# Deformable sampling on one core: taps stored by place in block, one tap load of 75 partitions, V by block rows

## Chip, cores and metric

The kernel runs on one NeuronCore of a Trainium2 chip. The metric is the device time of one launch in microseconds. Five engines work side by side and meet only at semaphores: TensorE (PE, matmuls; PEld are its weight loads), VectorE (DVE), ScalarE (ACT), GpSimd (POOL) and SyncE (SP). DMAs are issued by SP, ACT and POOL, each into a queue of its own, and run on 16 DMA engines.

## The reference

One layer over x of shape (8, 256, 64, 64): a deformable convolution, a residual, then a mixture of eight expert networks. The change lies in the convolution, which after a normalisation of x over its channels works as follows:

```python
v = (xh @ vp_w.T + vp_b).reshape(n, h, w, c)              # values, padded by one
om = (depthwise3x3(x) + dw_b) @ om_w.T + om_b             # per pixel and group: 9 x 2 offsets, 9 masks
# per pixel, group of 32 channels (8 groups) and kernel point p (9 of them):
#   place = pixel + kernel point + offset
acc  = corner(y0, x0, wy0 * wx0) + corner(y0, x1, wy0 * wx1)
acc += corner(y1, x0, wy1 * wx0) + corner(y1, x1, wy1 * wx1)     # bilinear gather in v
out = einsum('nglpc,nglp->nglc', acc, mask)
x1 = x + out @ op_w.T + op_b                              # back to channels first
```

If no offset is larger than one pixel, every pixel reads v only within a window of 5 x 5 pixels around itself, so the gather is a sum over 25 weights per pixel and group, called taps here.

## The kernel before

`conv_features` (the feature stage) goes through the 8 images in 64 chunks of 8 image rows (512 pixels). Its steps for one chunk are spread over several turns of a software pipeline: SP loads X two turns ahead, PE and DVE normalise it, PE makes the values (DVE adds the bias into VS), DVE and PE do the depthwise convolution (line 435 is DVE's part), PE makes offsets and masks, and ACT, POOL and DVE build the tap weights K[pixel, group, 32 places for 25 taps]. PE transposes K with the identity matrix (lines 374 to 381, `tr_mm`) into rows of taps by columns of pixels, and ACT, DVE and POOL split each f32 tap weight into three bf16 parts (PARTS = 3), whose sum is the f32 number. SP stores the parts (`taps_t`, line 176), the values (`v_pad`, line 182: two DMAs per chunk, of even and odd rows, of 1 KB per pixel), the offsets (line 187), and issues the load of a later X (line 191), in this order in each turn. ACT issues the DMAs that write zeros into the padding of `v_pad`.

`deform` (the sampling stage) cuts each image into blocks of 6 x 8 pixels: NBY = 11 block rows of NBX = 8 blocks. A block with a border of 2 reads 10 x 12 = 120 pixels of V (Q = 120 partitions). Three block rows make a strip, four strips an image (the last has two). A unit is a strip and one half of the channels (4 groups), so there are 8 units per image, and 88 block rows over all. For every place in a block (48 of them) one matmul of line 773 multiplies a shifted selection matrix SEL (stationary) by the taps KT of that place in all blocks and groups of the unit (moving): the result is a column of A, the matrix that leads from the 120 pixels to that place. Four such matmuls fill a bank of psA, and there are four banks; ACT (line 667, even banks) and DVE (line 665, odd banks) copy them to A. Then 64 matmuls of line 790 per block row and half multiply V by A, copies bring them to D, and line 804 projects with op_w a strip later. DVE adds x and the bias (line 740), POOL loads and stores x (lines 633 and 641).

KT is loaded by ACT's queue, three DMAs per unit, one for each bf16 part, into 32 partitions each (96 in all, of which 7 in 32 hold no tap). V is loaded by SP's queue (line 606), ten DMAs per block row: one for each of the 10 rows of the window, each into 12 partitions for the 8 blocks, in pieces of 1 KB. SP may load strip s + 2 only when the last D matmul of strip s has ended (the wait before `load_values` in `image`), because V has two buffers. PE's order is written out by hand: D matmuls of a block row, then a share of the next unit's tap matmuls, then a projection. The moving operand of line 773 is

```python
KT[:, u % 2, :, py:py + BH * (nby - 1) + 1:BH, px::BW]     # groups, block rows, every 8th pixel of an image row
```

`resample` is the general gather for larger offsets. It stands behind a flag that the feature stage sets; with these inputs the flag skips its loops. Behind it come routing, the experts and the combination.

Of the kernel before, what the change touches and what calls it, by code (L numbers as in the profile page):

```python
# [22 lines left out]
P = 128  # L23
# [12 lines left out]
def conv_features(nc, x, dw_w, dw_b, om_w, om_b, vp_w, vp_b, ident_d, mean_d,  # L36
                  v_pad, om_raw, taps_t, routed_x, room, passed):
# [14 lines left out]
    WP = W + 2 * HALO  # L52
    VR = v_pad.shape[1]
# [6 lines left out]
    with ExitStack() as ctx:  # L60
# [9 lines left out]
        ident = sb("p1_ident", [P, P])  # L70
        mean_w = sb("mean_w", [P, P])
# [56 lines left out]
        CONSTS, ZEROS = 16 * 9, 11  # L128
# [31 lines left out]

        @block.sync
        def _(sp):
            sp.wait_ge(zeroed, 1)
            loads = [(ident[:], ident_d), (mean_w[:], mean_d),
# [30 lines left out]
            for k in range(2):  # L195
                sp.wait_ge(v_st[k], 16 * B * NCH)
                sp.wait_ge(ks_st[k], 8 * B * NCH)
                sp.wait_ge(om_st[k], 8 * B * NCH)

        @block.scalar  # L200
        def _(act):
# [14 lines left out]
            vflat = v_pad.rearrange("n y w c -> n (y w c)")  # L216
            side = WP * C
            top = HALO * side + HALO * C
            below = (VR - HALO - H) * side + HALO * C

            def fill(n, c):


                if c < 2:
                    at, size = ((0, top), (VR * side - below, below))[c]
                    act.dma_start(vflat[n, at:at + size].rearrange("(p z) -> p z", p=P), zero[:, :size // P]) \
                        .then_inc(fill_st, 16)
                elif c == 2:
                    sides = vflat[n, 3 * side - HALO * C:3 * side - HALO * C + (H - 1) * side].rearrange(
                        "(y z) -> y z", z=side)[:, :2 * HALO * C]  # L230
                    act.dma_start(sides, zero[:H - 1, :2 * HALO * C]).then_inc(fill_st, 16)
                elif c < 3 + fills:
                    act.dma_start(xz[n, c - 3], zero[:]).then_inc(fill_st, 16)

# [9 lines left out]
            def step(i, e, s):  # L244
# [19 lines left out]
                for n, c, q, par in stage(i, e, s, SPLIT):  # L264
                    act.wait_ge(tr_mm, q + 1)
                    reach(act, ks_st[c % 2], stores(n, c, 16))
# [22 lines left out]
            act.wait_ge(fill_st, 16 * B * (3 + fills))  # L289
# [39 lines left out]
        def _(pe):  # L329
# [22 lines left out]
            def step(i, e, s):  # L352
# [53 lines left out]
        def _(dve):  # L406
# [98 lines left out]
def deform(nc, x, op_w, op_b, select_d, v_pad, taps_t, x1, passed):  # L505
# [16 lines left out]
    TR = PARTS * TAPP  # L522
    XS = 4
    WP, VR = v_pad.shape[2], v_pad.shape[1]
# [7 lines left out]
    with ExitStack() as ctx:  # L532
# [33 lines left out]
        V_IMG = [16 * RH * sum(len(strips[s]) for s in range(k, NS, 2)) for k in range(2)]  # L566
        KT_IMG = 16 * PARTS * NU // 2
# [27 lines left out]
        def _(sp):  # L595
# [162 lines left out]
        def _(pe):  # L758
# [3 lines left out]
            def matrices(n, u, b):  # L762
# [3 lines left out]
                if b == 0:  # L766
                    pe.wait_ge(kt_in[u % 2], n * KT_IMG + 16 * PARTS * (u // 2 + 1))
                nby = blocks_at(u // KC, b)
                size = GH * nby * NBX
                for a in range(APOS):  # L770
# [3 lines left out]
                                            KT[:, u % 2, :, py:py + BH * (nby - 1) + 1:BH, px::BW],  # L774
# [3 lines left out]
            def outputs(n, s, h, i):  # L778
# [4 lines left out]
                if h == 0 and i == 0:  # L783
                    pe.wait_ge(v_in[s % 2], n * V_IMG[s % 2] + 16 * RH * sum(len(strips[k]) for k in range(s % 2, s + 1, 2)))
# [46 lines left out]
def resample(nc, x, op_w, op_b, ident_d, pix, geo, v_pad, om_raw, sampled, x1, flag):  # L831
# [6 lines left out]
    WP = v_pad.shape[2]  # L838
# [4 lines left out]
    values = v_pad.rearrange("n y w (g c) -> (n y w g) c", g=G)  # L843
    om_t = om_raw.rearrange("n t p o -> (n t) p o")
    with ExitStack() as ctx:
# [17 lines left out]
        ROW = sb("ROW", [P, PT])  # L863
# [973 lines left out]
```

## Time and profile before

| | us |
|---|---|
| median of three runs (lowest, highest) | 5051.45 (5048.54, 5057.24) |
| span of the profiled execution, first to last instruction | 5047.0 |
| feature stage, to about | 1365 |
| sampling stage, with its start | 1366 to 2480 |
| routing, experts, combination | 2480 to 5047 |

For the profiled execution the profile gives only its span; the runs' times lie 1.5 to 10.2 us above it. Over the span PE is busy 83%, DVE 55%, ACT 43%, POOL 26%; these are means over stages that have different limits, so shares are read by stage. PEclk is the TensorE clock that was granted, as a share of 2.4 GHz: 0.50 is the lower of its two levels, 1.2 GHz. The DMA share is the mean busy share of the 16 DMA engines.

### The profile page before, as it was taken

Reading aid. Unit: us, or ns where it says so; the run is one execution under the profiler, and the core shown is the slowest. Engines: PE = TensorE matmul, PEld = TensorE weight load, DVE = VectorE, ACT = ScalarE, POOL = GpSimd, SP = SyncE. Lnnn points to the kernel's source line nnn. Section 1 sums busy time; section 2 is a strip of 40 time slices with the busy share of each in tenths; the row PEclk is TensorE's granted clock in tenths of the full one; section 3 lists DMA queues with packets and bytes.
Section 4 is the critical chain, followed back from the end, with each engine's and each line's share of the span. In section 5 each row is a group of like instructions: output and inputs, shape, how many; then the busy total and the mean of one; then the engine's idle time right before and its main releaser. Section 6 shows DMA issues by size and latency. Waiting matters only on the chain. (4 is left out here: it accounts for less than half of the span.)

```text
span 5047.0 us, 96713 instructions
## 1 busy us (share of the span) xinstructions
PE 4180.2 (83%) x33202; PEld 3416.3 (68%) x33202; DVE 2782.1 (55%) x5709; ACT 2171.4 (43%) x3576; POOL 1306.8 (26%) x1237
## 2 busy tenths in 40 slices
PE   7898898986388888899877759999999999997323
PEld 5666666664256666666666649999999999996222
DVE  1799999998423333333366665555555555553222
ACT  1355555554212121121122236666666666665222
POOL 0255555555401111111155530000000000001565
PEclk7999999998666667766755559999999999998555
DMA  3455555552377777877544443434444444433777
GB/s 103 130 165 166 163 167 169 173 159 96 91 174 188 192 190 187 195 184 192 140 139 140 140 147 131 156 135 151 137 149 144 142 149 137 155 131 118 256 242 248
DMA packets 529746, 803.76 MB, mean 159 GB/s; under 512 B 51803, under 2 KB 381373, under 8 KB 524341
## 3 DMA queue, kind: packets, MB, share of 16 engines
q1 hardware_dynamic: 421764, 497.21, 33.6%
q0 software_dynamic: 54000, 171.49, 10.3%
q10 hardware_dynamic: 53696, 131.29, 9.0%
q8 instruction: 176, 2.88, 0.3%
q14 instruction: 110, 0.89, 0.1%
HBM read 502.35 MB, written 297.47 MB: 158 GB/s over the span
## 5 line engine op out<-in xcount | busy, mean ns | idle before, releaser
L1537 DVE TENSOR_TENSOR h_split<-HM,h_split 128x512 fp32r<-128x512 f32 x568 | 386.7, 691 | 482.7 <-ACT h_split L1502 482.7
L1440 PE MATMUL psY<-w_split,h_split 128*128 128x256 f32 x2272 | 633.8, 279 | 0.0
L1441 PE MATMUL psY<-w_split,h_split 128*128 128x256 f32 x2272 | 627.8, 276 | 0.0
L1442 PE MATMUL psY<-w_split,h_split 128*128 128x256 f32 x2272 | 627.5, 276 | 0.0
L1520 ACT ACTIVATE HM<-psH,b_sb 128x512 f32<-128x512 f32 x568 | 390.6, 688 | 534.8 <-PE psH L1442 534.8
L435 DVE SCALAR_TENSOR_TENSOR psF<-XL,dw_sb,psF 128x512 f32<-128x512 f32 x768 | 547.1, 747 | 14.7 <-PE psF L397 13.5
L773 PE MATMUL psA<-KT,SEL 96*128 96x96 bf16 (+2 forms) x3072 | 484.4, 325 | 10.4 <-DVE SEL L730 10.3
L665 DVE COPY A<-psA 120x384 f32<-120x384 f32 (+2 forms) x384 | 197.0, 513 | 495.0 <-PE psA L773 494.6
L1427 POOL DMA_DIRECT2D ye<-Y x71 | 54.1, 762 | 1565.7 <-DVE Y L1564 1520.9
L1440 PE MATMUL psH<-x_split,w_split 128*128 128x512 f32 x1136 | 442.4, 389 | 8.2 <-DVE w_split L1537 8.2
L1442 PE MATMUL psH<-x_split,w_split 128*128 128x512 f32 x1136 | 448.5, 395 | 0.0
L1441 PE MATMUL psH<-x_split,w_split 128*128 128x512 f32 x1136 | 446.3, 393 | 0.0
L1441 PEld LDWEIGHTS psY<-w_split,h_split 128*128 128x128 f32 x2272 | 426.8, 188 | 0.0
L1440 PEld LDWEIGHTS psY<-w_split,h_split 128*128 128x128 f32 x2272 | 426.7, 188 | 0.0
L1442 PEld LDWEIGHTS psY<-w_split,h_split 128*128 128x128 f32 x2272 | 426.5, 188 | 0.0
L773 PEld LDWEIGHTS psA<-KT,SEL 96*128 96x128 bf16 x3072 | 333.8, 119 | 115.6 <-DMA opb_sb<-in_op_b 10.6
L397 PE MATMUL psF<-XL,dw_diag 128*128 128x512 f32 x512 | 287.1, 713 | 147.1 <-DVE F L435 140.4
L667 ACT ACTIVATE A<-psA 120x384 f32<-120x384 f32 (+2 forms) x384 | 174.5, 455 | 517.7 <-PE psA L773 516.7
L320 POOL TENSOR_TENSOR RM<-MTX,TENT 128x864 f32<-128x864 f32 (+1 forms) x192 | 372.1, 1968 | 0.0
L1686 PE MATMUL p_psT<-p_ident,YG 128*128 128x128 f32 x512 | 126.0, 427 | 278.1 <-DVEq L1730 278.1
L1502 ACT ACTIVATE h_split<-HM 128x512 fp32r<-128x512 f32 x568 | 345.5, 621 | 0.0
L1537 DVE TENSOR_TENSOR w_split<-w_sb,w_split 128x2048 fp32r<-128x2048 f32 x142 | 319.1, 2289 | 44.1 <-ACT w_split L1508 44.1
(177 smaller groups left out, 8086.8 us busy)
## 6 DMA issues: line engine op xcount, KB each, us to landing
w_sb<-in_w SPq DMA_DIRECT2D x142, 1024.0 KB, 8.2
V<-v_pad SPq DMA_DIRECT2D x880, 96.0 KB
taps_t<-KB SPq DMA_DIRECT2D x64, 768.0 KB, 3.7
KT<-taps_t ACTq DMA_DIRECT2D x144, 288.0 KB, 7.6
xe<-zero ACTq DMA_DIRECT2D x40, 1024.0 KB
p_XR<-xe SPq DMA_DIRECT2D x71, 512.0 KB, 4.7
ye<-Y POOLq DMA_DIRECT2D x71, 512.0 KB, 4.4
X<-in_x SPq DMA_DIRECT2D x64, 512.0 KB, 5.1
```

The costliest lines, as they stand in the source:

```text
L320: nc.gpsimd.tensor_tensor(RM[:, k, :, first:], mtx, ty[:, :, first:], ALU.mult).then_inc(rm_done, 1)
L397: last = nc.tensor.matmul(psF[:, h], dw_diag[:, k, h], XL[:, par, h, RC * c + t // 3:RC * c + t // 3 + RC, t % 3:t % 3 + W], start=(k == 0 ...
L435: nc.vector.scalar_tensor_tensor(out, src, dw_sb[:, h, t:t + 1], acc, ALU.mult, ALU.add) \
L665: nc.vector.tensor_copy(dst, src).then_inc(a_out[1], 1)
L667: nc.scalar.activation(dst, src, ACT.Copy).then_inc(a_out[0], 1)
L773: last = nc.tensor.matmul(psA[:, b % 4, a * size:(a + 1) * size], SEL[:, at:at + P], KT[:, u % 2, :, py:py + BH * (nby - 1) + 1:BH, px::BW ...
L1440: nc.tensor.matmul(out, a[0], b[0], start=start, stop=False)
L1441: nc.tensor.matmul(out, a[0], b[1], start=False, stop=False)
L1442: return nc.tensor.matmul(out, a[1], b[0], start=False, stop=stop)
L1502: nc.scalar.activation(HS[:, 0, m], HM[:, m % HB], ACT.Copy).then_inc(h_high, 1)
L1520: nc.scalar.activation(HM[:, m % HB], psH[:, m % 2], ACT.Relu, bias=B1[:, s, m:m + 1]) \
L1537: return nc.vector.tensor_tensor(part, whole, high, ALU.subtract)
```

## The change

The taps are stored with the pixels of each image row in another order: first all pixels that are the first column of their block, then all second columns, and so on. This comes from the transposing matmul, which uses a permutation matrix (`turn`) in place of the identity. The moving operand of line 773 then takes 8 neighbouring pixels of KT. The three parts of a tap lie side by side in `taps_t`, so that the 25 taps with their parts are 75 rows, loaded by one DMA into 75 partitions; SEL has 75 rows. The tap store becomes two DMAs, one per half. V is stored by block rows with the border already in it: `v_blk[image, block row, column, row of 10, channel]`. An image row that lies in two block rows is stored in both; the 120 pixels of a block then have one step in memory, and a block row is loaded by one DMA. The padding of zeros is written by five DMAs per image in place of three. `resample` computes its addresses for the new layout.

```diff
+        def value_rows(c):
+
+            parts = []
+            for r in range(2):
+                rows = [HALO + RC * c + 2 * t + r for t in range(NT)]
+                for by in range(NBY):
+                    held = [t for t in range(NT) if 0 <= rows[t] - BH * by < RH]
+                    if held:
+                        parts.append((r, by, held[0], len(held), rows[held[0]] - BH * by))
+            return parts
...
-                    sp.dma_start(taps_t[n, :, :, N * c:N * (c + 1)].rearrange("r p w -> p r w"),
-                                 KB[:, c % 2].rearrange("p r h w -> p (r h) w")).then_inc(ks_st[c % 2], 16)
+                    for h in range(KC):
+                        sp.dma_start(taps_t[n, h, :, :, N * c:N * (c + 1)], KB[:, c % 2, :, h]).then_inc(ks_st[c % 2], 16)
                 for n, c, q, par in stage(i, e, s, VALUE):
                     sp.wait_ge(v_ready, q + 1)
-                    for r in range(2):
-                        y = HALO + RC * c + r
-                        sp.dma_start(
-                            v_pad[n, y:y + 2 * NT - 1:2, HALO:HALO + W, :].rearrange("t w c -> w t c"),
-                            VS[W * r:W * (r + 1), c % 2]).then_inc(v_st[c % 2], 16)
+                    for r, by, t, k, at in value_rows(c):
+                        sp.dma_start(v_blk[n, by, HALO:HALO + W, at:at + 2 * k - 1:2, :],
+                                     VS[W * r:W * (r + 1), c % 2, t:t + k]).then_inc(v_st[c % 2], 16)
...
+                pads = []
+                if c == 0:
+                    pads = [(vflat[n, :ends].rearrange("(p z) -> p z", z=edges), zero[:ends // edges, :edges]),
+                            (v_blk[n, 0, HALO:HALO + W, :HALO, :].rearrange("x r c -> x (r c)"), zero[:W, :HALO * C])]
+                elif c == 1:
+                    low = HALO + H - BH * (NBY - 1)
+                    pads = [(vflat[n, NBY * side - ends:].rearrange("(p z) -> p z", z=edges), zero[:ends // edges, :edges]),
+                            (v_blk[n, NBY - 1, HALO:HALO + W, low:, :].rearrange("x r c -> x (r c)"),
+                             zero[:W, :(RH - low) * C])]
                 elif c == 2:
-                    sides = vflat[n, 3 * side - HALO * C:3 * side - HALO * C + (H - 1) * side].rearrange(
-                        "(y z) -> y z", z=side)[:, :2 * HALO * C]
-                    act.dma_start(sides, zero[:H - 1, :2 * HALO * C]).then_inc(fill_st, 16)
+                    between = vflat[n, side - ends:side - ends + (NBY - 1) * side].rearrange(
+                        "(b z) -> b z", z=side)[:, :2 * ends].rearrange("b (k z) -> b k z", z=ZB)
+                    pads = [(between, zero[:NBY - 1].unsqueeze(1).broadcast_to([NBY - 1, 2 * ends // ZB, ZB]))]
...
-                                K[:, c % 2, G * t + 4 * h:G * t + 4 * h + 4].rearrange("p g u -> p (g u)"), ident[:])
+                                K[:, c % 2, G * t + 4 * h:G * t + 4 * h + 4].rearrange("p g u -> p (g u)"), turn_sb[:])
...
-                        reach(dve, v_st[c % 2], stores(n, c, 32))
+                        reach(dve, v_st[c % 2], value_stores(n, c))
...
-    TR = PARTS * TAPP
+    TR = PARTS * TAPS
...
-                    for r in range(RH):
-                        corner = v_pad[n, BH * by + r, 0, 0:1]
-                        src = bass.AP(corner.tensor, corner.offset, [[C, RW], [BW * C, NBX], [1, C]])
-                        sp.dma_start(V[r:r + RH * (RW - 1) + 1:RH, s % 2, NBX * i:NBX * (i + 1)], src) \
-                            .then_inc(v_in[s % 2], 16)
+                    corner = v_blk[n, by, 0, 0, 0:1]
+                    src = bass.AP(corner.tensor, corner.offset, [[C, Q], [BW * RH * C, NBX], [1, C]])
+                    sp.dma_start(V[:, s % 2, NBX * i:NBX * (i + 1)], src).then_inc(v_in[s % 2], 16)
...
-            parts = taps_t.rearrange("n (r h) (g p) w -> n r h p g w", r=PARTS, g=GH)
+            parts = taps_t.rearrange("n h (g p) r w -> n h (p r) g w", g=GH)
 
             def load_taps(n, u):
                 s, h = divmod(u, KC)
                 c0 = NM * strips[s][0]
                 size = W * sum(height(by) for by in strips[s])
-                for r in range(PARTS):
-                    act.dma_start(KT[TAPP * r:TAPP * (r + 1), u % 2].rearrange("p g y w -> p g (y w)")[:, :, :size],
-                                  parts[n, r, h, :, :, c0:c0 + size]).then_inc(kt_in[u % 2], 16)
+                act.dma_start(KT[:, u % 2].rearrange("p g y w -> p g (y w)")[:, :, :size],
+                              parts[n, h, :TR, :, c0:c0 + size]).then_inc(kt_in[u % 2], 16)
...
-                                            KT[:, u % 2, :, py:py + BH * (nby - 1) + 1:BH, px::BW],
+                                            KT[:, u % 2, :, py:py + BH * (nby - 1) + 1:BH, NBX * px:NBX * (px + 1)],
...
-    for g in range(P // TAPP):
-        for tap in range(TAPS):
-            select[TAPP * g + tap, last + tap % 5 * RH + tap // 5] = 1
+    for tap in range(TAPS):
+        select[PARTS * tap:PARTS * (tap + 1), last + tap % 5 * RH + tap // 5] = 1
+    turn = np.zeros((P, P))
+    turn[p, p // W * W + p % BW * (W // BW) + p % W // BW] = 1
```

## Rows read from the trace of the kernel before

**Rows 1.** Busy time by stage: us, busy us (instructions) of each engine, PEclk, DMA share, GB/s.
```profile
800.00:1200.00 400.00, 348.62 (x1617) 257.21 (x1617) 378.88 (x668) 204.26 (x339) 211.91 (x132) 0.95 0.50 158
...
1366.00:1407.00 41.00, 8.29 (x49) 5.87 (x49) 4.17 (x10) 2.94 (x6) 3.13 (x4) 0.50 0.90 191
1407.00:2480.00 1073.00, 969.03 (x14992) 677.87 (x14992) 346.91 (x642) 214.41 (x466) 124.87 (x172) 0.71 0.75 185
```

**Rows 2.** Groups by line: count, busy us, mean ns, idle before and releaser.
```profile
L773 PE MATMUL psA<-KT,SEL 96*128 96x96 bf16 (+2 forms) x3072 | 484.4, 325 | 10.4 <-DVE SEL L730 10.3
...
L665 DVE COPY A<-psA 120x384 f32<-120x384 f32 (+2 forms) x384 | 197.0, 513 | 495.0 <-PE psA L773 494.6
...
L667 ACT ACTIVATE A<-psA 120x384 f32<-120x384 f32 (+2 forms) x384 | 174.5, 455 | 517.7 <-PE psA L773 516.7
```

**Rows 3.** Timeline of PE from 1485: start us, length us, group of matmuls.
```profile
1485.80 2.82 PE L773 MATMUL psA<-KT,SEL 96*128 96x96 bf16 x16
1488.44 2.76 PE L804 MATMUL psP<-D,op_sb 128*128 128x384 f32 x8
...
1491.95 1.97 PE L773 MATMUL psA<-KT,SEL 96*128 96x64 bf16 x16
1493.85 0.89 PE L790 MATMUL psD<-A,V 120*32 120x48 f32 x64
...
1497.39 1.11 PE L773 MATMUL psA<-KT,SEL 96*128 96x32 bf16 x16
```

**Rows 4.** Timeline of PE at the first D matmuls of images one and two.
```profile
1407.00 1.51 PE L790 MATMUL psD<-A,V 120*32 120x48 f32 x64 [22.38 <-DMA V<-v_pad]
...
1541.04 1.51 PE L790 MATMUL psD<-A,V 120*32 120x48 f32 x64 [7.49 <-DMA V<-v_pad]
1542.48 2.82 PE L773 MATMUL psA<-KT,SEL 96*128 96x96 bf16 x16
```

**Rows 5.** Busy time in four short stretches, columns as in Rows 1.
```profile
1390.00:1405.00 15.00, 0.00 (x0) 0.00 (x0) 0.00 (x0) 0.00 (x0) 0.00 (x0) 0.50 0.87 184
...
1480.00:1490.00 10.00, 10.00 (x108) 6.59 (x107) 3.83 (x8) 2.45 (x5) 2.91 (x4) 1.00 0.72 211
...
1540.00:1550.00 10.00, 8.96 (x189) 6.97 (x193) 2.69 (x5) 2.45 (x5) 2.17 (x3) 0.50 0.96 253
...
3500.00:3530.00 30.00, 30.00 (x204) 27.36 (x203) 16.96 (x18) 21.97 (x31) 0.97 (x2) 1.00 0.52 184
```

**Rows 6.** Timeline of PE in the expert stage.
```profile
3504.96 0.28 PE L1442 MATMUL psY<-w_split,h_split 128*128 128x256 f32 x1
3505.08 0.28 PE L1440 MATMUL psY<-w_split,h_split 128*128 128x256 f32 x1
```

**Rows 7.** Waits of the sampling stage, 1365 to 2480: us, times, longest.
```profile
PE psD L790 <- DMA V<-v_pad: 73.0, 11, 22.4
```

**Rows 8.** DMA issues: count, KB each, median us to landing.
```profile
V<-v_pad SPq DMA_DIRECT2D x880, 96.0 KB
...
KT<-taps_t ACTq DMA_DIRECT2D x144, 288.0 KB, 7.6
...
XR<-in_x POOLq DMA_DIRECT2D x80, 384.0 KB, 8.3
```

**Rows 9.** Line 606, the V load: issue ns min, median, max; first and last start.
```profile
L606 SPq DMA_DIRECT2D V<-v_pad x880: 781/793/2296, 1369.0 to 2436.6; - x176
```

**Rows 10.** Waits of SP from 1500 to 2340: us, times, longest.
```profile
SPq L616 <- PE psD L790: 163.1, 18, 15.5
```

**Rows 11.** Timeline of one chunk in the feature stage.
```profile
625.30 1.43 SPq L182 DMA_DIRECT2D v_pad<-VS  x2
...
627.88 0.83 SPq L191 DMA_DIRECT2D X<-in_x  x1
...
638.77 1.45 PE L370 MATMUL psM<-X,mean_w 128*128 128x512 f32 x3
```

**Rows 12.** Line 191, the X load.
```profile
DMA to landing us min/median/max: 3.8/5.1/7.9
```

More of the change, by code:

```diff
@@ L51, in conv_features @@
     TK = 3 * PT
-    WP = W + 2 * HALO
-    VR = v_pad.shape[1]
+    NBY, WP = v_blk.shape[1], v_blk.shape[2]
     ZB = 2048
@@ L159, in stores, with value_stores @@
             return n * (each * NCH // 2) + each * (c // 2)
+        def value_rows(c):
[7 more added lines that the diff above has]
+            return parts
+        def value_stores(n, c):
+            before = [16 * len(value_rows(k)) for k in range(c % 2, NCH, 2)]
+            return n * sum(before) + sum(before[:c // 2])
         @block.sync
@@ L215, in _ @@
                 "b f (p z) -> b f p z", p=P)
[L216 to L219, printed above, removed]
-            def fill(n, c):
[L224 to L227, printed above, removed]
+            vflat = v_blk.rearrange("n b x r c -> n (b x r c)")
+            column = RH * C
+            side = WP * column
+            ends = HALO * column
+            edges = 512
+            PADS = 5
+            def fill(n, c):
+                pads = []
[7 more added lines that the diff above has]
+                             zero[:W, :(RH - low) * C])]
                 elif c == 2:
-                    sides = vflat[n, 3 * side - HALO * C:3 * side - HALO * C + (H - 1) * side].rearrange(
-                        "(y z) -> y z", z=side)[:, :2 * HALO * C]
-                    act.dma_start(sides, zero[:H - 1, :2 * HALO * C]).then_inc(fill_st, 16)
+                    between = vflat[n, side - ends:side - ends + (NBY - 1) * side].rearrange(
+                        "(b z) -> b z", z=side)[:, :2 * ends].rearrange("b (k z) -> b k z", z=ZB)
+                    pads = [(between, zero[:NBY - 1].unsqueeze(1).broadcast_to([NBY - 1, 2 * ends // ZB, ZB]))]
                 elif c < 3 + fills:
                     act.dma_start(xz[n, c - 3], zero[:]).then_inc(fill_st, 16)
+                for dst, src in pads:
+                    act.dma_start(dst, src).then_inc(fill_st, 16)
             def offsets(i, e, s, r):
@@ L288, in _ @@
             stream(act, step)
-            act.wait_ge(fill_st, 16 * B * (3 + fills))
+            act.wait_ge(fill_st, 16 * B * (PADS + fills))
         @block.gpsimd
@@ L564, in deform @@
         block = ctx.enter_context(nc.Block())
-        V_IMG = [16 * RH * sum(len(strips[s]) for s in range(k, NS, 2)) for k in range(2)]
-        KT_IMG = 16 * PARTS * NU // 2
+        V_IMG = [16 * sum(len(strips[s]) for s in range(k, NS, 2)) for k in range(2)]
+        KT_IMG = 16 * NU // 2
         A_IMG = NU * AB
@@ L783, in outputs @@
                 if h == 0 and i == 0:
-                    pe.wait_ge(v_in[s % 2], n * V_IMG[s % 2] + 16 * RH * sum(len(strips[k]) for k in range(s % 2, s + 1, 2)))
+                    pe.wait_ge(v_in[s % 2], n * V_IMG[s % 2] + 16 * sum(len(strips[k]) for k in range(s % 2, s + 1, 2)))
                 pe.wait_ge(d_out[r % 2], n * (ROWS // 2) + (r // 2 if r >= 2 else 0))
@@ L828, in _, with resample @@
             images(pe, image)
-def resample(nc, x, op_w, op_b, ident_d, pix, geo, v_pad, om_raw, sampled, x1, flag):
+def resample(nc, x, op_w, op_b, ident_d, pix, geo, v_blk, om_raw, sampled, x1, flag):
     B, C, HW = x.shape
@@ L837, in resample @@
     TI = HW // P
-    WP = v_pad.shape[2]
+    NBY, WP = v_blk.shape[1], v_blk.shape[2]
     CG = C // G
@@ L1745, in metaformer_layer @@
     OM = om_w.shape[1]
-    rows = BH * -(-H // BH) + 2 * HALO
     assert CAP % TM == 0 and T % TM == 0
@@ L1770, in metaformer_layer @@
         wgt = sb("wgt", [P, T // P])
[L1771 to L1772 removed]
+        conv_features(nc, x, dw_w, dw_b, om_w, om_b, vp_w, vp_b, cst["ident"], cst["mean"], cst["turn"],
+                      v_blk, om_raw, taps_t, xe[0:E * CAP], room, passed)
         all_partitions(nc, cst["ident"], room[:, 0:1], near[:], ALU.add, 0.0, ALU.is_le, "near")
[L1774 to L1775 removed]
+        deform(nc, x, op_w, op_b, cst["select"], v_blk, taps_t, x1, passed)
+        resample(nc, x, op_w, op_b, cst["ident"], cst["pix"], cst["geo"], v_blk, om_raw, sampled, x1, near[:])
         route(nc, x1, gate_w, gate_b, cst, xe, CAP, NJ, tables, yrow, wgt, passed)
@@ L1797, in constants @@
     tile, g = np.arange(T // P)[:, None], np.arange(G)[None]
-    rows = BH * -(-H // BH) + 2 * HALO
     per = H * W // P
-    geo = np.stack([P // W * (tile % per) + 0 * g, tile // per * rows * (W + 2 * HALO) * G + g], -1)
+    geo = np.stack([P // W * (tile % per) + 0 * g, tile // per * -(-H // BH) * (W + 2 * HALO) * RH * G + g], -1)
     made = {
-        "ident": np.eye(P), "mean": np.full((P, P), 1 / C), "select": select, "pix": pix,
+        "ident": np.eye(P), "mean": np.full((P, P), 1 / C), "select": select, "turn": turn, "pix": pix,
         "geo": geo.reshape(-1, 2), "tri": np.triu(np.ones((P, P)), 1), "own": E * cap + np.arange(T // P)[None] * P + p[:, None],
```

46 lines of the change are left out of this document (26 added, 20 removed).

## Prediction

> **What bounds the kernel now.** I read the busy shares by stage first, because a share of the whole span mixes stages with different limits. [rows 1] gives three stretches. In the feature stage (800 to 1200 us) DVE is busy 378.88 of 400 us: it is the bound, and DMA share is 0.50. In the sampling stage (1407 to 2480, after a start of 41 us) PE is busy 969 of 1073 us at a mean granted clock of 0.71, and DMA share is 0.75 at 185 GB/s. What follows (routing, experts, combining) is not touched. So what counts is the sampling stage and the feature stage's cover.
>
> Inside the sampling stage I went by PE lines. The tap matmul of line 773 has the largest single share: 484.4 us busy for 3072 matmuls [rows 2]. The timeline shows what it costs apiece. Sixteen of them with 96 columns take 2.82 us, with 64 columns 1.97, with 32 columns 1.11 [rows 3]. A step of 32 columns costs 0.85 us for 16, or 53 ns each: 1.66 to 1.68 ns per column and next to nothing fixed. And they take the same 2.82 us while the granted clock is 1.00 (2.4 GHz, the ten us from 1480) and while it is 0.50 (1.2 GHz, from 1540) [rows 3 to 5]. The array's clock does not set this price. Where a moving operand lies unbroken, in the expert matmuls at clock 1.00, 256 columns follow each other in 0.11 us [rows 5, 6], 0.45 ns per column, each with its own weight load. Line 773 reads every eighth bf16 element of KT, 16 bytes apart. I take the reading of KT as the price.
>
> The second view is the waits. PE waits 73.0 us for V in 11 places, 22.4 of it at the start [rows 7], 7.49 where the second image begins [rows 4]. V comes by 880 DMAs of 96 KB, each issued in at least 0.78 us [rows 8, 9]; of the 840 us from 1500 SP waits only 163 us for PE [rows 10], so for the rest it is occupied with V. Thus V's queue would bind soon if PE alone became faster.
>
> **Part by part.**
>
> *Taps by place in block.* The transposing matmul gets a permutation in place of the identity: the same count and shape, nothing in time. At line 773 the eight elements of a row are now neighbours, 16 bytes in a run. Per image there are 18 sets of 16 with 96 columns, 4 with 64, 2 with 32: 288, 64 and 32 matmuls, 3072 in all as in [rows 2]. Before, by the steps (16 x 96 columns: 2.64 us to the start of what follows, 64 columns: 1.90 [rows 3]): 18 x 2.65 + 4 x 1.90 + 2 x 1.0 = 57 us per image. After, from below: PE has been seen to take a pair of weight load and matmul in 1.11/16 = 69 ns at most, some 58 without the last one's latency, and nothing shows a smaller time: 384 x 58 ns = 22 us. At 1.2 GHz 96 contiguous columns would need about 80 ns (0.45 ns doubled is 0.9, so 80 to 86): 288 x 0.083 + 96 x 0.058 = 29 us. With both clocks mixed as now, 26 us. So **31 us per image** go (28 to 35); the upper bound of the cost is the price of now, a saving of zero, if the step is not the cause. I take 31, since the row with unbroken columns is the nearest like operation. If the saving is whole, the copies of A come next: 12 per unit alternate between ACT (455 ns) and DVE (513 ns) [rows 2], 4 banks in 1.0 to 1.1 us of copying against 0.93 to 1.3 of matmuls, and the D matmuls and projections between give them room. A longer wait at each of 64 unit ends, up to 0.5 us, is 4 us per image at most.
>
> The Trainium skill speaks of just this read: "Advanced Engine Details and Errata", section "SBUF Cachelines", says that SBUF lines are 16 bytes and that a read wants at least two hits per line for full rate. Reads 16 bytes apart never hit a line twice; the new run of eight bf16 fills one. By that rule the sum would be the one above; the price of now agrees (1.7 against 0.45 ns per column).
>
> *One tap load of 75 partitions.* Three DMAs on ACT's queue become one, 7 dead partitions of every 32 are no longer moved: 96 x 4 x 2304 bytes become 75 x 4 x 2304, 0.885 to 0.691 MB per full unit. Per image 6.3 to 4.9 MB. ACT's issue time falls; ACT is 20% busy here, worth nothing.
>
> *V by block rows.* Ten loads of 96 KB per block become one of 960 KB: 110 issues per image become 11. The bytes stay, 10.8 MB per image, in pieces of 1 KB as before. What a large issue costs SP no row shows; at worst it is as long as the ten it replaces, at least 7.8 us, and that is still less than the nearly 12 us that a block takes now. What stays is the transfer. Per image: V 10.8, taps 4.9, XR in and out 4.2 each (384 KB blocks [rows 8]) = 24.1 MB against 25.5. The stage moves 185 GB/s at share 0.75 [rows 1], so 247 at full share: **98 us per image**. Bounds: 184 GB/s at 0.87, with V almost alone, gives 211 and 114 us; 253 at 0.96 gives 264 and 91 us [rows 5].
>
> By the Trainium skill ("DMA: Bandwidth & Descriptors", section on why a DMA increments its semaphore by 16) a copy runs on the largest number of engines, up to 16, that divides the outer sizes: V's 12 partitions would use 12 engines, 120 use 15; taps fall from 16 (32 partitions) to 15 (75). By it the busiest engine carries 10.8/12 + 6.3/16 + 8.4/16 = 1.82 MB per image before and 10.8/15 + 4.9/15 + 8.4/16 = 1.57 after; at 185/(0.75 x 16) = 15.4 GB/s per engine that is an estimated floor of 102 us in place of 98. The share of 0.87 with V almost alone fits 12 engines and a rest only roughly.
>
> *The start.* The first V strip lands after 38 us (1369.0 to 1407.0) [rows 4, 9]. Then the first strip of V (2.95 MB) shares the engines with two units of taps (1.38) and four loads of XR (1.57): 5.9 MB at 247 GB/s take 24 us, 26 with the landing. So 12 us are saved (0 to 15).
>
> *Storing V by block rows.* Rows in the halo of two blocks are stored twice: 104 row stores per image for 64, 33.5 to 54.5 MB over the feature stage, and 40 DMAs per image for 16, four to six per chunk at 0.7 us (two take 1.43 [rows 11]). Tap stores become two per chunk (one more issue, under 0.7 us), the fills get two more issues per image on ACT. What is queued behind them on SP: the OM store and the load of X. X is issued at 627.88, 2.6 us after V's stores, lands 5.1 us later (7.9 at most), and its first user starts at 638.77 [rows 11, 12]. It would be issued 2 to 3 us later and stand behind 0.4 MB more, 2 us at 247 GB/s: it lands at about 638 in place of 633, just in time; after that PE has idle time, as DVE is the bound. I count nothing (0 to +15 us). DMA there rises from 0.50 to about 0.6. The extra constant of 64 KB delays the start by one issue, under 1 us. The fallback sampler with its seven more DVE steps is skipped by its flag (before, it only loads its constants).
>
> **Sum.** An image takes 1073/8 = 134 us. PE's chain: 134 - 31 - 6 (V waits, 50.6/8) = 97. DMA's chain: 98. Two chains of one length do not overlap perfectly: strips have three blocks but the last has two, V of strip s+2 may only start when strip s has ended, and round the stage of V the XR and tap loads share the engines. I add a tenth: **107 us**, 27 less, 8 x 27 = 216, and 12 at the start: 228 us. The span is 5047.0, so 4819; the median of the runs is 4.4 over the span: **about 4825 us**.
>
> **Rivals.**
> - *The column price stays* (the tap matmul is slow for another reason, such as its 2-byte operand). For it: the trace holds no unbroken bf16 read of size to compare. Against it: that the price ignores the clock, which speaks for memory. Then PE's chain is 128 us and DMA is hidden: 50 + 12 us go, 4990.
> - *Transfers become the bound harder than I count*: PE gives up its 31 us, but V at the lower rate (211 GB/s) takes 114 us per image and with the uneven strips some 120: 8 x 14 + 10 = 122 less, 4930. For it: the share of 0.96 in the ten us from 1540. Against: no more issues of 96 KB, and fewer bytes.
> - *PE wins alone*: transfers hide entirely, 97 us per image: 308 less, 4743.
> - *Slower*: SP in the feature stage. V's stores scatter 1 KB pieces 10 KB apart, 22 MB more; if they hold up X behind them on SP's queue past DVE's need, each of 64 chunks gets longer. It eats the gain of 228 us from 3.6 us per chunk on; at 5 us the time is 5047 + 320 - 228, near 5140. Against it: the wait must first use up the 5 us between X's landing and its use, and then PE's idle time.
>
> **How the numbers follow.** Forecast 55%, transfers harder 17%, PE alone 13%, column price stays 11%, slower 4%. The range 4740 to 4955 takes in the first three, with the bounds of 97 and 122 us per image. A measurement here can tell 0.2%, 10 us. Faster: all but the last case and a small part of the second and fourth, 93%; within 0.2%, 3%; slower 4%.
>
> **What would show it.** In the new trace 16 tap matmuls should take 0.95 to 1.4 us, and longer at clock 0.50 than at 1.00 with 96 columns; if they still take 2.8, the reading of KT was not the price. PE's waits for V should lie at strip starts, with DMA share at 0.85 or more; if it stays at 0.75 and PE waits little, PE alone won. Line 435's chunks should keep their period; if PE's line 370 waits for X, the stores were not hidden. The first D matmul should start some 26 us after the first V issue. The forecast is wrong if the stage from its first D matmul takes more than 960 or less than 780 us.

## The result and the profile after

The changed kernel takes 4934.44 us (median of four runs, 4926.93 to 4940.16), the kernel before beside it 5054.34: a ratio of 0.9763, 95% interval 0.9742 to 0.9783. It is faster by 2.4%, inside the forecast range, 109 us above the forecast itself and 4 us above the rival in which transfers bind harder. That rival's time came, but its mechanism did not.

Busy time by stage of the kernel after, columns as in [rows 1] (the sampling stage from its first D matmul to its end):

```profile
800.00:1200.00 400.00, 347.56 (x1621) 257.48 (x1620) 380.07 (x670) 206.47 (x340) 212.00 (x132) 0.95 0.61 178
1366.00:1402.00 36.00, 4.53 (x57) 4.06 (x61) 4.17 (x10) 2.95 (x6) 3.13 (x4) 0.50 0.89 203
1402.00:2356.00 954.00, 708.93 (x14969) 524.24 (x14965) 331.94 (x635) 201.01 (x466) 121.29 (x168) 0.72 0.82 195
```

The kernel before, with the same 14969 matmuls of PE in the 1061 us from 1407, had 962 us of them busy and 99 idle. Now 709 us are busy and 245 idle, of 954. PE got back 253 us of work and spent 146 more standing still; the balance, 107 us, is nearly the whole gain. One image takes 119 us in place of 133.

The tap matmul by shape (as in [rows 2]), and PE's waits with the engine or transfer that ended them (us, times, longest), kernel after:

```profile
L792 PE MATMUL psA<-KT,SEL 75*128 75x96 bf16 x2256 | 177.2, 255 | 3.6 <-issue 2.9 <-ACT A L687 0.2
```

```profile
PE psD L809 <- issue: 212.5, 78, 7.5
...
PE psD L809 <- DVE A L685: 18.9, 21, 1.0
PE psD L809 <- DMA V<-v_blk: 18.5, 1, 18.5
```

V is waited for once, at the start. Of [rows 7]'s 73.0 us nothing else is left, yet PE waits far longer than before, and for "issue": the profile shows no semaphore that came last. (Before, the line of that name had 33.0 us in 25 places.) The timeline of PE in the second image says where:

```profile
1525.06 1.51 PE L809 MATMUL psD<-A,V 120*32 120x48 f32 x64 [6.77 <-issue]
1526.50 1.46 PE L792 MATMUL psA<-KT,SEL 75*128 75x96 bf16 x16
1527.89 1.17 PE L809 MATMUL psD<-A,V 120*32 120x48 f32 x43
1532.34 0.70 PE L809 MATMUL psD<-A,V 120*32 120x48 f32 x21 [3.28 <-issue]
...
1540.92 1.34 PE L809 MATMUL psD<-A,V 120*32 120x48 f32 x54
1544.54 0.48 PE L809 MATMUL psD<-A,V 120*32 120x48 f32 x10 [2.28 <-issue]
...
1557.60 0.80 PE L809 MATMUL psD<-A,V 120*32 120x48 f32 x56
1560.03 0.29 PE L809 MATMUL psD<-A,V 120*32 120x48 f32 x8 [1.63 <-issue]
1560.25 0.85 PE L792 MATMUL psA<-KT,SEL 75*128 75x96 bf16 x16
```

PE stops after 43 of 64 matmuls, after 54, after 56. Line 809's matmuls of one group have no wait between them, so PE waits for no data there; what is left is the instruction itself. Between the first and second of these stops lie 251 pairs of weight load and matmul, between the second and third 250; over the stage the distances are near 125 or 250. The DMA view of the stage (1402 to 2356) counts a queue of its own for instructions (packets, MB, share of 16 engines):

```profile
q8 instruction: 125, 2.05, 0.9%
```

125 packets of 16.4 KB for 14969 pairs: 120 pairs each. So PE's stream is brought in by DMA packet by packet. I call the stops inside a group *supply stalls*. Counting those of 0.25 us and more: 25.7 us in 13 places before, 167.8 in 69 after. That they are waits for packets can be read from the trace, which has the start and the length of every packet: in all 69 places PE goes on 1.2 to 1.65 us after a packet of this queue has landed (1.57, 1.45 and 1.43 us at the three stops above), though a packet comes only every 7.3 us in the median. In the kernel before it is the same in all 13 places (1.4 to 1.7 us). A packet is under way for 1.1 us in the median, before for 1.3. So it does not move more slowly; it starts late.

A second kind of stop stands at the first D matmul of images two to seven (6.77 us above, 43.6 us in all six places). There PE goes on 1.8 us after a packet has landed. PE's loop runs over the first seven images and so jumps back six times; image eight is written out behind the loop, and PE runs into it without a stop:

```profile
2255.49 0.89 PE L809 MATMUL psD<-A,V 120*32 120x48 f32 x64
```

### The profile page after: what moved, and what is told of

Same layout as the page of the kernel before. It is cut to its first block and busy times, and to the rows that moved or that the text cites. A ratio compares the mean times of both kernels' runs of the same rounds, so it can differ in the third digit from the quotient of the medians.

```text
span 4938.4 us, 94984 instructions
## 1 busy us (share of the span) xinstructions
PE 3926.6 (80%) x33202; PEld 3267.4 (66%) x33202; DVE 2771.8 (56%) x5709; ACT 2161.3 (44%) x3576; POOL 1307.7 (26%) x1237
## 5 line engine op out<-in xcount | busy, mean ns | idle before, releaser
L809 PE MATMUL psD<-A,V 120*32 120x48 f32 (+1 forms) x11264 | 231.0, 244 | 256.7 <-issue 212.5
L809 PEld LDWEIGHTS psD<-A,V 120*32 120x32 f32 x11264 | 191.6, 138 | 322.2 <-issue 304.7
## 6 DMA issues: line engine op xcount, KB each, us to landing
V<-v_blk SPq DMA_DIRECT2D x88, 960.0 KB, 15.7
```

What stands on the lines that cost most here:

```text
L809: last = nc.tensor.matmul(psD[CG * g:CG * (g + 1), r % 2, NPOS * bx:NPOS * bx + size], V[:, s % 2, k, P * h + CG * g:P * h + CG * (g + 1)] ...
```

## Experiments

All times are medians, ratios are to the kernel before on the same chip, with 95% intervals.

**e1: V in ten DMAs per block row again** (from the new layout; kernel after otherwise).
```diff
-                    src = bass.AP(corner.tensor, corner.offset, [[C, Q], [BW * RH * C, NBX], [1, C]])
-                    sp.dma_start(V[:, s % 2, NBX * i:NBX * (i + 1)], src).then_inc(v_in[s % 2], 16)
+                    for r in range(RH):
+                        corner = v_blk[n, by, 0, r, 0:1]
+                        src = bass.AP(corner.tensor, corner.offset, [[RH * C, RW], [BW * RH * C, NBX], [1, C]])
+                        sp.dma_start(V[r:r + RH * (RW - 1) + 1:RH, s % 2, NBX * i:NBX * (i + 1)], src) \
+                            .then_inc(v_in[s % 2], 16)
```


> The changed kernel with V loaded by ten DMAs per block row again (12 partitions each), from the new block-row layout. Theory A (in the changed kernel PE's idle time inside groups of D matmuls, 168 us in 69 places, is PE's instruction supply, held up while the large V loads fill the DMA engines): the loads come at SP's pace of 0.8 to 1 us, so these stalls fall below 70 us; but SP's issuing binds again (110 issues per image), with waits for V at the strips' starts; about 4930. Theory B (the lost gain is V landing late, instruction supply plays no part): the stalls inside groups stay as they are and V waits grow, 4960 or more. Theory C (PE simply outruns its instruction supply whatever the DMAs do): stalls inside stay near 168 us.

Measured: 4924.29, 0.9733 [0.9696, 0.977], not to be told from the kernel after. But the waits changed places:
```profile
PE psD L811 <- DMA V<-v_blk: 176.6, 21, 21.1
PE psD L811 <- issue: 101.8, 42, 5.0
```
Drawn out over more time, V is late at 21 of the 32 strips, and the supply stalls are fewer (100.7 us in 39 places, where theory A had them below 70). One load of 960 KB brings V in time, with more supply stalls. Both cost the same.

**e2: the order of the taps alone** (kernel before, with `turn` in the transpose and the contiguous slice of KT; V and tap loads as before).
```diff
-                                K[...].rearrange("p g u -> p (g u)"), ident[:])
+                                K[...].rearrange("p g u -> p (g u)"), turn_sb[:])
-                                            KT[:, u % 2, :, py:..., px::BW],
+                                            KT[:, u % 2, :, py:..., NBX * px:NBX * (px + 1)],
```


> The kernel before with the tap order alone changed (permuting transpose, eight neighbouring elements read by the tap matmul); V and the tap loads as before. By the step of the prediction the tap matmuls give up 31 us per image on PE (16 of them in 0.85 to 1.46 us). A: V's queue with its ten loads per block row binds at 110 to 120 us per image, stalls inside D groups stay below 70 us; 4930 to 4980. B: the same time, but the waits are all for V. C: stalls inside rise to some 170 us because PE is as fast as in the changed kernel, 4940.

Measured: 4939.46, 0.9769 [0.9731, 0.9807]: the whole gain of the change, from this part alone. The stage, columns as in [rows 1], and the wait for V:
```profile
1403.80:2357.00 953.20, 629.76 (x14969) 468.13 (x14970) 327.08 (x636) 196.81 (x466) 121.82 (x168) 0.79 0.86 207
```
```profile
PE psD L791 <- DMA V<-v_pad: 200.8, 24, 26.3
```
Supply stalls are 113.5 us besides. The stage is as long as that of the kernel after, but made up otherwise: PE stands still for 323 us in place of 245, and the same number of matmuls keeps it busy for 630 us in place of 709, at a granted clock of 0.79 in place of 0.72.

**e3: all but the order of the taps** (kernel after, with the identity and the slice `px::BW`).
```diff
-                                K[...].rearrange("p g u -> p (g u)"), turn_sb[:])
+                                K[...].rearrange("p g u -> p (g u)"), ident[:])
-                                            KT[:, u % 2, :, py:..., NBX * px:NBX * (px + 1)],
+                                            KT[:, u % 2, :, py:..., px::BW],
```


> The changed kernel with the old tap order (identity transpose, every eighth element read by the tap matmul); V and tap loads as changed. All theories: 16 tap matmuls take 2.82 us again. A: V's bursts still hold up instructions, so stalls inside D groups stay over 80 us, and the time is 5010 to 5050. B: no waits for V, PE's chain of 128 us per image, 4990. C: stalls inside fall to 30 us, as PE is slow again, 4990.

Measured: 5081.3, 1.0048 [1.003, 1.0066]. The other two parts of the change, by themselves, make the kernel slower by half a per cent, more than any of the three theories had:
```profile
PE psD L809 <- issue: 105.7, 54, 7.5
PE psD L809 <- DVE A L685: 17.8, 21, 1.0
PE psD L809 <- DMA V<-v_blk: 15.3, 1, 15.3
```
The waits for V of [rows 7] are gone as forecast, 58 us; "issue" has grown by 73, from 33.0. Of the growth, 44 us are the six stops at the images' starts, and 28 are supply stalls: 54.0 us in 34 places, under the 80 of theory A and above the 30 of theory C. Against the kernel after, which differs from e3 in the order of the taps alone and has 167.8 us, this shows that supply stalls grow with PE's pace as well.

**e4: V paced** (kernel after; a block row of V is loaded as soon as the block row in its slot has been used, with a semaphore per slot, not three at a time when the strip ends).
```diff
-                        sp.wait_ge(d_mm, n * ROWS + rows_through(KC * s + KC - 1))
-                        load_values(n + (s + 2) // NS, (s + 2) % NS)
+                        for i in range(len(strips[(s + 2) % NS])):
+                            sp.wait_ge(d_mm, n * ROWS + row_at(s, KC - 1, min(i, len(strips[s]) - 1)) + 1)
+                            load_block(n + (s + 2) // NS, (s + 2) % NS, i)
```


> The changed kernel, but SP loads each block row of V as soon as the block row before it in the same place has been used (not when the whole strip has), and PE waits for each block row of V by itself. Same DMAs, same bytes, less of a burst. A: both V's waits (47 us at strip starts) and the stalls inside D groups (168 us) shrink, the latter to 100 or less: 4850 to 4890. B: V's waits go, 4885, stalls inside as before. C: the same 4885, stalls inside unchanged or more.

Measured: 4893.0, 0.967 [0.9636, 0.9704]. The first D matmul starts at 1389.5, 12 us earlier, since it waits for one block row and not three. Supply stalls are 166.1 us, as before the edit: spreading the loads within a strip does not help them. The stage is 29 us shorter, and that is not less standing still: PE is busy for 675 us in place of 709, at a granted clock of 0.74.

**f1: V loaded for the first two strips only** (kernel after; later strips multiply by old V).
```diff
-                        load_values(n + (s + 2) // NS, (s + 2) % NS)
...
-                    pe.wait_ge(v_in[s % 2], n * V_IMG[s % 2] + 16 * sum(len(strips[k]) for k in range(s % 2, s + 1, 2)))
+                    pe.wait_ge(v_in[s % 2], 16 * STRIP)
```


> The changed kernel with V loaded for the first two strips only and never again (later strips are computed from old values); everything else as changed, so the sampling stage moves 13.3 MB per image in place of 24.1. Theory T (the engines that carry V's pieces are full, and PE waits for them in two forms, for V and for instructions): stalls inside D groups fall below 40 us, the waits at strip starts go, and an image takes PE's own 90 to 97 us: 4740 to 4770. Theory C (PE outruns its instruction supply whatever the DMAs do): stalls inside stay near 168 us, only the waits at strip starts go: 4890.

Measured: 4742.83, 0.9389 [0.9358, 0.9421]. The stage, columns as in [rows 1], and PE's waits:
```profile
1403.30:2162.60 759.30, 630.60 (x14969) 472.72 (x14969) 328.73 (x635) 197.27 (x466) 121.24 (x168) 0.80 0.50 139
```
```profile
PE psD L808 <- issue: 99.2, 40, 5.1
```
Supply stalls halve, to 80.8 us in 33 places; theory T had them below 40. The six stops at the images' starts fall from 43.6 to 17.7 us. PE's own work also shrinks by 78 us, at a granted clock of 0.80 in place of 0.72; so of the 195 us by which the stage is shorter, 78 are not standing still.

**f2: the same loads at the same moments, into a buffer that nobody reads** (kernel after; PE multiplies by the V of the first strip, so it cannot wait for V after the start; SP also waits until the loads before have landed).
```diff
-                        load_values(n + (s + 2) // NS, (s + 2) % NS)
...
+                        load_values(n + (s + 2) // NS, (s + 2) % NS, 1)
...
-                                                V[:, s % 2, k, P * h + CG * g:P * h + CG * (g + 1)],
+                                                V[:, 0, k, P * h + CG * g:P * h + CG * (g + 1)],
```


> The changed kernel with the same loads of V at the same moments, but into a buffer that no matmul reads (the D matmuls always read the first strip); so PE can't wait for V after the start. Theory I (instructions held up by the loads are the main loss): stalls inside D groups stay at 150 us or more and the time falls only by the 47 us of waits at strip starts, to 4880 to 4900. Theory D (V's landing is what PE waits for, the stalls inside are a detail): the time falls towards 4800.

Measured: 4946.05, 0.9788 [0.9758, 0.9817]: the time of the kernel after, with all its stalls:
```profile
PE psD L812 <- issue: 209.4, 73, 8.2
...
PE psD L812 <- DMA V<-v_blk: 19.6, 1, 19.6
```
Supply stalls are 161.3 us in 66 places. With f1 this settles it: it is not V's data that PE lacks. V's traffic delays something else, and by the packets' times in the traces that is PE's instructions. The stops at the starts of images also stay (47.4 us in six places), so they are not waits for V either; theory I had taken them for that, and so its time of 4880 to 4900 did not come.

**f3: e4 with five loads of 24 partitions per block row.**
```diff
+                for q in range(0, Q, 24):
+                    src = bass.AP(corner.tensor, corner.offset + q * C, [[C, 24], [BW * RH * C, NBX], [1, C]])
+                    sp.dma_start(V[q:q + 24, s % 2, NBX * i:NBX * (i + 1)], src).then_inc(v_in[s % 2][i], 16)
```


> The paced kernel (each block row of V loaded as soon as its place is free, waited for by itself; 4893) with each block row in five loads of 24 partitions in place of one of 120. If a fetch of instructions is served better beside smaller loads (as in the run with ten loads, 101 us inside D groups against 168), stalls inside fall to 110 or less and the time to 4850 to 4870, SP's issuing (55 per image) being no bound. If only the bytes in flight matter, as theory T has it, the time stays within 15 us of 4893.

Measured: 4891.85, 0.9685 [0.9653, 0.9716], as e4. The time does not depend on the size of one DMA, and supply stalls do not fall (188.2 us). But the stops at the images' starts do, from 43.9 us in e4 to 18.5; the second image:
```profile
1515.46 0.89 PE L815 MATMUL psD<-A,V 120*32 120x48 f32 x64 [3.23 <-issue]
```
In the six places the packet starts at most 0.7 us after PE has stopped, with a DMA share of 0.91 to 0.97 in the four that I read; in e4 and in the kernel after it starts 3.6 to 4.7 us after, in f1 at most 0.3. So the bytes in flight alone do not say how late a packet starts.

**f4: V in runs of 8 KB** (kernel after; the same bytes from addresses that lie together, so V's values are others).
```diff
-                    corner = v_blk[n, by, 0, 0, 0:1]
-                    src = bass.AP(corner.tensor, corner.offset, [[C, Q], [BW * RH * C, NBX], [1, C]])
+                    corner = v_blk[n, min(by, NBY - 2), 0, 0, 0:1]
+                    src = bass.AP(corner.tensor, corner.offset, [[NBX * C, Q], [C, NBX], [1, C]])
```


> The changed kernel with V's loads of the same number and bytes, but each partition's 8 KB read as one run of memory in place of eight runs of 1 KB (the values are then not the right ones). T in the form that the pieces of 1 KB set the rate: a load lands in 8 to 10 us in place of 15.7, the DMA share falls, waits and stalls shrink by half or more: 4800 to 4850. If bytes alone set the rate: within 15 us of 4934.

Measured: 4899.29, 0.9693 [0.9665, 0.972]: 35 us less. A load lands in 12.5 us in place of 15.7, and supply stalls fall only to 148.0 us. In the profiled execution the stage is 27 us shorter, and 20 of them are PE's work at a granted clock of 0.75. So small pieces are a part of the price, and most of the stalls stay without them.

**g1: e4 with PE's loop over the images written out.**
```diff
-            images(pe, image)
+            for n in range(B):
+                image(n, n == B - 1)
```


> The kernel of e4_paced with one edit: TensorE's loop over the images in the sampling stage is written out eight times, so that its instruction stream is straight from the first image to the last; the other engines keep their loops. What is open: at each image's first D matmul TensorE stands some 7 us with no semaphore outstanding (7 times, 48 us in e4_paced), and it stood there too where no V was awaited (f2_unread). Theory L (the jump back at the loop's end makes the instruction queue fetch from the top again, and that fetch waits behind data in flight): the idle at the images' starts falls from 48 us to under 12, and the time from 4893 to 4840-4860; the stalls inside groups of D matmuls stay at 150-190 us. Rival (those 7 us are a wait for data or for a copy of A which the profile does not name, or are the same supply stall as inside the groups, which falls there by chance): the idle stays at 40-55 us, 4880-4905.

Measured: 4861.53, 0.9614 [0.9599, 0.9628], the fastest that loads all of V. The start of the second image:
```profile
1506.58 4.59 PE L828 MATMUL psP<-D,op_sb 128*128 128x384 f32 x16
1511.10 0.89 PE L814 MATMUL psD<-A,V 120*32 120x48 f32 x64
1511.92 0.85 PE L797 MATMUL psA<-KT,SEL 75*128 75x96 bf16 x16
1512.70 0.89 PE L814 MATMUL psD<-A,V 120*32 120x48 f32 x64
1513.52 0.26 PE L797 MATMUL psA<-KT,SEL 75*128 75x96 bf16 x2
1518.24 1.30 PE L797 MATMUL psA<-KT,SEL 75*128 75x96 bf16 x14 [4.46 <-issue]
```
PE runs into every image without a stop and comes, in this one, to a supply stall 3 us later, inside a group of tap matmuls. All of the 43.9 us of e4 (six places, not the seven and 48 us of the expectation) are gone from the images' starts, but most of them return as supply stalls at the tap matmuls ("issue" there: 37.9 us in 13 places, 4.5 in one place in e4). In sum PE stands still 13 us less (237 in place of 250) and is busy 17 us less (658 in place of 675, at a granted clock of 0.75 in place of 0.74). The DMA view of this kernel's stage (1393 to 2288) counts seven instruction packets less than that of the kernel after, as many as the loop had passes, and 127 pairs to a packet:
```profile
q8 instruction: 118, 1.93, 1.0%
```
The jump back was the cause of the stops at the images' starts: they stand where PE jumps back, not at image eight, and go with the jump. That the packet of the loop's head is not asked for before the jump is the likely reading; no run shows when a packet is asked for.

**g2: e4 with tap loads, x loads and x1 stores on SP's queue too,** each at the same point of the work.
```diff
-                act.dma_start(KT[:, u % 2].rearrange("p g y w -> p g (y w)")[:, :, :size], ...)
+                sp.dma_start(KT[:, u % 2].rearrange("p g y w -> p g (y w)")[:, :, :size], ...)
...
-                    pool.dma_start(XR[:, k, :, :W * height(by)], columns(x, n, by)).then_inc(xr_in[k], 16)
+                sp.dma_start(XR[:, k, :, :W * height(by)], columns(x, n, by)).then_inc(xr_in[k], 16)
```


> The kernel of e4_paced with one edit: the tap loads (ScalarE's queue) and the x loads and x1 stores (GpSimd's queue) are issued by SyncE too, each at the same point of the work, so that all data of the sampling stage go through one queue instead of three; bytes and sizes are unchanged. Theory R (the DMA engines take turns between queues, so the instruction queue's turn comes once in four with three data queues and once in two with one): stalls inside the groups of D matmuls fall from 166 us to 70-110, and the time from 4893 to 4800-4850. Theory B (what delays TensorE's instructions is how many data bytes are in flight at the moment of the fetch, whatever queue they are in): stalls stay at 150-190 us and the time at 4880-4910. Rival on the slower side (one queue is first in, first out: the tap and x loads stand behind a 96 KB block row of V, and a wait for one slot holds back what is behind it): KT and x waits appear in front of the psA matmuls and the residual, 4910-4990.

Measured: 4919.68, 0.9721 [0.9702, 0.9739], slower than e4. "issue" has not moved (210.4 us in e4), and a wait for taps has come:
```profile
PE psD L826 <- issue: 215.3, 80, 8.8
PE psA L809 <- DMA KT<-taps_t: 49.1, 12, 13.4
```
Supply stalls are 163.6 us, where theory R had 70 to 110: fewer data queues do not help them. The wait for taps is the one that the rival on the slower side named, taps behind V in one queue (a block row of V is 960 KB).

**g3: g1 and g2 together.**


> Both edits, g1_unrolled and g2_one_queue. The two act at different places (images' starts; inside the groups), so by L and R their gains add: 4750-4810. By L and B: 4840-4870. If g2_one_queue turns out slower by its queue's order, this stands as much above g1_unrolled as g2_one_queue above e4_paced.

Measured: 4909.63, 0.9705 [0.9685, 0.9725], 48 us above g1: one queue costs more than the loop gives.

**h1: the kernel before with PE's loop written out.**
```diff
-            images(pe, image)
+            for n in range(B):
+                image(n, n == B - 1)
```


> The kernel before with the one edit of g1_unrolled: TensorE's loop over the images in the sampling stage is written out. Of the 50.6 us of waits for V behind the start, 45.5 stand at the first D matmuls of images two to eight, and the prediction took all of it for late V. Theory L (those 45.5 us are the jump back at the loop's end; the trace names V because a V load landed last): the seven waits shrink to under 1.5 us each, and the time falls by 25 to 45 us to 5015-5035 (not always all of it, since V's queue then has less time in hand). Rival V (V was late there, as predicted): the seven waits keep 5 to 7.5 us each and the time is 5050-5066.

Measured: 5049.21, 0.9979 [0.9968, 0.999], 0.2% less. The waits at the starts of images stay:
```profile
1817.15 1.51 PE L790 MATMUL psD<-A,V 120*32 120x48 f32 x64 [8.74 <-DMA V<-v_pad]
```
In the kernel before V really was late there (47.5 us over the seven places, 45.5 with the loop), also at image eight, which no jump precedes (7.5 us with the loop). What the jump cost there lay behind V's wait.

## Why the prediction came out as it did

*The tap matmuls* (-31 us per image): right. PE's busy time fell by 253 us, 32 per image. Sixteen with 96 columns take 0.85 us at a granted clock of 1.00 and 1.46 at 0.50; they took 2.82 at either level [rows 3, 4]. Now they depend on the clock, and both values lie just outside the band of 0.95 to 1.4 that I named. e2 and e3 show that this one part is all the gain. I took the mix of the two clocks as it was, and in the kernel after it was (0.72, before 0.70). It need not have been: in e2 and f1, at 0.79 and 0.80, the same number of matmuls took 79 us less, ten per image. The Trainium skill ("Advanced Engine Details and Errata", section "SBUF Cachelines") asks for two hits in a line of 16 bytes; the traces agree: 2.82 us with one hit, 1.46 or 0.85 with eight (e2 too, with 96 partitions as before).

*V waits* (-6 us per image): the waits went, the time did not. 54.5 us of waiting for V left the list and the jump back at the images' starts, which V had covered, took its place (43.6 us after; g1, h1). I named what is late next as the copies of A: waits for them grew only from 14.8 us for DVE to 18.9, and from 0.4 for ACT to 6.9. That PE could be late behind a jump was in no view that I read, since V's wait ended last there.

*Transfers* (98 us per image, "two chains" and a tenth on top: 107): this is the step that failed. The tenth is 10 us; 22 came. I treated DMA as a chain beside PE's, which costs nothing while it is the shorter one. PE did not wait for data at all after the start: with the share at 0.82, no transfer of V or taps ended a wait. But the transfers lengthened PE's own chain, by late instructions: (167.8 - 25.7)/8 = 18 us per image. The sum closes: 97 for PE's chain, 18 for supply stalls, and 43.6 us at the starts of images, 5 for each of the eight, give 120, and 119 was measured. The bytes and the full rate of 247 GB/s were about right (195/0.82 = 238). The rival "transfers bind harder" gave 120 us per image and 4930 by another mechanism, V's lower rate; its time is right by accident. Its mark would have been waits for V at each strip and a share over 0.85, as I wrote; e1 has those waits (176.6 us), the kernel after does not. The Trainium skill's count of engines ("DMA: Bandwidth & Descriptors", section on why a DMA increments its semaphore by 16) had made 102 us of the 98; no run here tells the two apart.

*The start* (-12 us): the first V issue to the first D matmul took 30.5 us (1371.3 to 1401.8), 7.5 less and not 12; 26 had been forecast.

*The feature stage* (0 to +15): right at the low end. The first V issue moved from 1369.0 to 1371.3. DMA share rose from 0.50 to 0.61 as forecast, DVE stayed the bound (380.07 of 400 us).

*One tap load, one V load:* SP's occupation ended as forecast (its issue is 0.42 us in the median; it now waits 735 of the 840 us from 1500 for PE, 163 before [rows 10]). It bought nothing: e1 and e2, without it, take the time of the kernel after, and e3, with it alone, is slower than the kernel before.

What stays open: why PE's work differs between kernels with the same number of matmuls. It is 709 us in the kernel after, 675 in e4, 631 in f1 and 630 in e2, at mean granted clocks of 0.72, 0.74, 0.80 and 0.79. Fewer stops are not the reason, for e2 stands still longest; nor does the mean clock tell all, for e1 has 652 us at 0.73. What sets the granted clock was not tried apart. Neither was it tried to shorten PE's instruction stream, which would meet supply stalls directly.

## What to carry to other kernels

Before adding up what a shorter PE chain gives, ask what shares the DMA engines with PE's instructions: idle time called "issue" in the middle of a group without waits, at regular counts of instructions, is a sign of the instruction stream coming late. Here it grew with PE's pace and with the data in flight, and the times of the instruction queue's packets showed it. A wait that is removed uncovers what it covered: at a loop's end look for the jump, and try the loop written out where its body is long. Of a change in several parts run each alone: here one part brought all of the gain, and the rest, alone, took half a per cent.

## What was not expected of the hardware

- Supply stalls: 26 us in the stage before, 54 with the new loads and the old order of the taps (e3), 168 after, 81 with V's loads left out (f1), with 124 or 125 instruction packets of 16.4 KB in each. What shows is that they grow with PE's pace and with the data in flight, and that PE goes on 1.2 to 1.65 us after a packet has landed; why a packet starts late (its place among the engines, or a fetch that is asked for late) no run tells.
- At a jump back to the head of the stage's loop PE stood still for 6.8 to 7.5 us in the kernel after, 2.8 to 3.2 in f1, with a DMA share of 0.50 over the stage, and 2.8 to 3.6 in f3, with V in loads of 24 partitions. The Trainium skill ("Advanced Engine Details and Errata", section "Control Flow Timing") gives about 51 ns for an unconditional branch and 108 for one that compares. The stops here are far longer than either, with the wait for the packet in them; no run times the branch alone.
- A strided read of bf16 elements 16 bytes apart costs the same at either level of the clock; the unbroken one 0.55 ns per column at 2.4 GHz and 0.95 at 1.2, the weight loads included (0.85 and 1.46 us for 16 x 96).
